# The last layer norm of a decoder layer's tail: from three engines to two VectorE passes

### What is the reference?

```python
x = x + attn(layernorm(x))                    # qkv, softmax over 1024 keys, out projection
x = x + xattn(layernorm(x), ctx)
xf = layernorm(x)                             # the input of the feed-forward part
mag = spline of the tile that the routing picks for the token
y = xf + mag * directions[tile] * output_scale
mu = y.mean(axis=-1); var = ((y - mu) ** 2).mean(axis=-1)
x = x + (y - mu) / jnp.sqrt(var + EPS_LN) * norm_gamma + norm_beta
```

### What was edited?

ACT's `norm` of the last norm goes away, and so do `norm_bias` there, `gamma` as a plain product and POOL's `x3`. In their place DVE makes two passes over each tile with `scalar_tensor_tensor`: `gamma` is now (y - mean) * gamma, which needs the mean alone, and `x3` is that times rstd plus the residual. ACT still takes Ln and Exp for the root, as a stage `root` of its own. A pair of tiles is now four DVE instructions of 128x256, each with both tensor operands in SBUF, where it was one DVE instruction of 128x512, two on ACT and one on POOL. In the list, all pairs' `gamma` come first, one pair a step, then all `x3`.

```diff
     plan.put("stats", j, 3)
     yield EARLY
-    plan.put("rstd", j, 3)
+    plan.put("root", j)
     for pair in range(nt // 2):
         yield LATE
-        plan.put("norm", j, 3, pair)
-        if pair:
-            plan.put("gamma", j, pair - 1)
-            plan.put("x3", j, pair - 1)
-    yield LATE
-    for pair in range(nt // 2 - 1, nt // 2):
         plan.put("gamma", j, pair)
+    for pair in range(nt // 2):
+        yield LATE
         plan.put("x3", j, pair)
     plan.put("store", j)
...
+            def last_root(j):
+                root(spaces[j], "root", j)
...
             def gamma_(j, pair):
-                tiles = spaces[j].b[:, 2 * pair:2 * pair + 2, :]
-                dve.wait_ge(*after("normed", "norm", j, 3, pair))
-                vector.tensor_tensor(tiles, tiles, gamma.unsqueeze(1).broadcast_to([P, 2, D]), ALU.mult).then_inc(S["gamma"])
+                space = spaces[j]
+                dve.wait_ge(*after("moments", "stats", j, 3))
+                for i in range(2 * pair, 2 * pair + 2):
+                    vector.scalar_tensor_tensor(out=space.b[:, i, :], in0=space.b[:, i, :], scalar=space.moments[:, i, 0:1],
+                                                in1=gamma[:, :], op0=ALU.subtract, op1=ALU.mult).then_inc(S["gamma"])
+
+            def x3(j, pair):
+                space = spaces[j]
+                dve.wait_ge(*after("gamma", "gamma", j, pair))
+                dve.wait_ge(*after("rstd", "root", j))
+                dve.wait_ge(*after("beta", "beta", j, pair))
+                for i in range(2 * pair, 2 * pair + 2):
+                    vector.scalar_tensor_tensor(out=space.b[:, i, :], in0=space.b[:, i, :], scalar=space.rstd[:, 0, i:i + 1],
+                                                in1=space.a[:, i, :], op0=ALU.mult, op1=ALU.add).then_inc(S["x3"])
...
-            def x3(j, pair):
-                pool.wait_ge(*after("gamma", "gamma", j, pair))
-                pair_op(pair, spaces[j].b, spaces[j].b, spaces[j].a, ALU.add).then_inc(S["x3"])
```

More of the change, by code:

```diff
@@ L113 @@
     "out_proj": {"out_proj": 1}, "residual_bias": {"residual_bias": 1}, "x1": {"x1": 1, "bn_stats": 1},
-    "stats": {"moments": NT_TIMES}, "rstd": {"ln_var": 1, "rstd": 1, "norm_bias": 1}, "norm": {"normed": 2},
+    "stats": {"moments": NT_TIMES}, "rstd": {"ln_var": 1, "rstd": 1, "norm_bias": 1}, "norm": {"normed": 2}, "root": {"ln_var": 1, "rstd": 1},
     "norm_T": {"norm_T": 1}, "output_bias": {"output_bias": 1}, "norm_ev": {"normT": 1},
@@ L126 @@
     "gathered_ev": {"small": 1}, "directions": {"directions": 1}, "spline": {"spline": 4}, "mag": {"mag": 4},
-    "y": {"y": 2}, "y_stats": {"bn_stats": 2}, "gamma": {"gamma": 1}, "beta": {"beta": 1}, "x3": {"x3": 1},
+    "y": {"y": 2}, "y_stats": {"bn_stats": 2}, "gamma": {"gamma": 2}, "beta": {"beta": 1}, "x3": {"x3": 2},
 }
@@ L1239, in norm @@
                     act.wait_ge(*after("norm_T", "norm_T", j, 1, KC - 1))
-                normalise(spaces[j], spaces[j].b if k == 3 else spaces[j].a, spaces[j].b, pair)
+                normalise(spaces[j], spaces[j].a, spaces[j].b, pair)
             def x_split(t, c):
@@ L1404, in _ @@
             stages = {
-                "x_rstd": x_rstd, "rstd": rstd, "x_norm": x_norm, "norm": norm, "x_split": x_split, "softplus": softplus, "k_split": k_split, "k_high": k_high, "q_split": q_split,
+                "x_rstd": x_rstd, "rstd": rstd, "root": last_root, "x_norm": x_norm, "norm": norm, "x_split": x_split, "softplus": softplus, "k_split": k_split, "k_high": k_high, "q_split": q_split,
                 "max_d": max_d, "scores": scores, "raw_out": raw_out_, "inv": inv, "k2T": k2T_, "norm_ev": norm_ev, "q2_ev": q2_ev,
@@ L1801, in _ @@
                 "cal_b": cal_b, "cal_d": cal_d, "cal_g": cal_g, "first_max": first_max,
-                "tile_scores": tile_scores, "mag": mag_, "y": y, "y_stats": y_stats, "gamma": gamma_,
+                "tile_scores": tile_scores, "mag": mag_, "y": y, "y_stats": y_stats, "gamma": gamma_, "x3": x3,
             }
@@ L1962, in _ @@
                 "residual_bias": (residual_bias, "residual_bias"), "output_bias": (output_bias, "output_bias"),
[L1963 removed]
+                "k2_block": (k2_block_, "k2_block"), "normal2": (normal2, "weights2"), "cal_e": (cal_e, "knot"),
                 "cal_h": (cal_h, "knot"), "pick_tiles": (pick_tiles, "picked"), "pick_one": (pick_one, "picked"),
```

### What did one profiled run look like?

One profiled execution on the slowest core, in us unless ns is written; L12 is line 12 of the kernel. 1 busy time (PEld: TensorE's weight loads), 2 busy tenths in 40 slices (PEclk: granted clock), 3 DMA queues, 4 the chain that ended last, 5 costly groups with the idle time before them and its releaser, 6 DMA issues.

```text
span 1898.8 us, 27587 instructions
## 1 busy us (share of the span) xinstructions
PE 1759.8 (93%) x9172; PEld 855.7 (45%) x9172; DVE 1142.3 (60%) x2736; ACT 1168.6 (62%) x1586; POOL 936.4 (49%) x870
## 2 busy tenths in 40 slices
PE   4999999999999999999999999999999999999973
PEld 2544453454544444354544445445454445444442
DVE  6565647566385755747466674756637575666454
ACT  3567756667566665666566675666756665667533
POOL 2345535555544554546644553554554455445623
PEclk7999999999999999999999999999999999999985
DMA  5200000100200000010200000010010000000000
GB/s 156 52 12 1 1 12 1 23 12 12 56 1 12 1 23 1 1 34 1 67 1 1 12 12 12 1 23 12 12 45 1 1 1 23 1 1 1 23 1 12
DMA packets 96607, 32.33 MB, mean 17 GB/s; under 512 B 76304, under 2 KB 90704, under 8 KB 96464
## 3 DMA queue, kind: packets, MB, share of 16 engines
q1 hardware_dynamic: 96464, 30.56, 7.7%
HBM read 13.48 MB, written 4.19 MB: 9 GB/s over the span
## 4 chain that ended last, share of the span: by engine, by line
PE 72%; DVE 11%; ACT 7%; issue 5%; POOL 4%; DMA 0%; POOLq 0%; ACTq 0%; DVEq 0%; SPq 0%
PE attended L1026 20%; PE key_scores L1007 18%; PE misc L936 7%; PE misc L1066 6%; PE max_scores L985 5%; PE misc L1036 3%; DVE relu L1554 2%; PE misc L1090 2%; ACT relu L1290 2%; PE misc L1122 2%; PE misc L1081 1%; ACT probs L1299 1%; PE misc L1111 1%; PE misc L941 1%; POOL prob_sum L1857 1%
## 5 line engine op out<-in xcount | busy, mean ns | idle before, releaser
L1299 ACT ACTIVATE probs<-key_scores 128x1024 f32<-128x1024 f32 x512 | 524.0, 1023 | 471.7 <-PE key_scores L1007 387.6
L1857 POOL TENSOR_TENSOR prob_sum<-prob_sum,probs 128x512 f32<-128x512 f32 x384 | 493.8, 1286 | 134.0 <-ACT probs L1299 110.1
L1026 PE MATMUL attended<-probs,values 128*64 128x512 f32 x2048 | 558.0, 617 | 0.1
L1554 DVE CUSTOM_DVE_ANT_0 relu<-max_scores,relu 128x512 f32<-128x512 f32 x512 | 332.9, 688 | 340.0 <-PE max_scores L985 339.0
L1007 PE MATMUL key_scores<-q_high,k_chain 64*128 64x512 f32 x2048 | 458.7, 444 | 18.9 <-ACT probs L1299 18.1
L1007 PEld LDWEIGHTS key_scores<-q_high,k_chain 64*128 64x128 f32 x2048 | 191.9, 184 | 459.9 <-issue 237.9
L1290 ACT ACTIVATE relu<-max_scores 128x1024 f32<-128x1024 f32 x256 | 261.0, 1019 | 24.7 <-PE max_scores L985 24.7
L1574 DVE TENSOR_TENSOR running_sum<-running_sum,probs 128x512 f32<-128x512 f32 x384 | 266.5, 694 | 12.8 <-ACT probs L1299 4.2
L1853 POOL TENSOR_TENSOR prob_sum<-probs 128x512 f32<-128x512 f32 x64 | 82.3, 1286 | 362.3 <-PE misc L1036 361.4
L985 PE MATMUL max_scores<-k_max,q_high 64*128 64x512 f32 x1024 | 212.3, 411 | 23.5 <-DVE row_max L1554 17.0
L1007 PE MATMUL key_scores<-q_low,k_chain 64*128 64x512 f32 x1024 | 203.2, 393 | 0.0
(11 more groups left out here) (415 smaller groups left out, 1961.0 us busy)
## 6 DMA issues: line engine op xcount, KB each, us to landing
k_chain<-k_chain SPq DMA_DIRECT2D x32, 256.0 KB, 3.5
shift_row<-row_max SPq DMA_DIRECT2D x512, 0.5 KB, 2.0
buf_a<-in_x SPq DMA_DIRECT2D x8, 512.0 KB, 4.0
k_max<-k_max SPq DMA_DIRECT2D x16, 256.0 KB, 3.4
x_in<-in_x SPq DMA_DIRECT2D x7, 512.0 KB, 4.3
out_x<-buf_b SPq DMA_DIRECT2D x7, 512.0 KB, 3.0
heads_out<-in_qkv_wT SPq DMA_DIRECT2D x1, 1536.0 KB, 8.6
wo<-in_o_wT SPq DMA_DIRECT2D x1, 1024.0 KB, 6.4
```

What stands on the lines that cost most here:

```text
L1026: tensor.matmul(attended[head * HD:(head + 1) * HD, :], values_of(b, g // 2)[:, kt, g % 2 * HD:(g % 2 + 1) * HD], prob_slot(u, kt, head), ...
L1299: scalar.activation(probs[(u * KT + kt) % len(probs)][:, :, :], key_scores[:, :, :], ACT.Exp).then_inc(S["exp"])
L1554: vector.tensor_tensor_reduce(out=relu[:, head, :], in0=max_scores[:, head, :], in1=relu[:, head, :], scale=1.0, scalar=-3.4e38, op0=ALU.a ...
L1857: gpsimd.tensor_tensor(prob_sum[1][:, :], prob_sum[1][:, :], probabilities, ALU.add).then_inc(S["prob_sum1"])
```

### How long did it take before?

| what | value |
|---|---|
| median of 3 runs | 1901.93 us (1900.57 to 1902.13) |
| the profiled execution's own time | 1900.59 us |
| its span | 1898.8 us, 27587 instructions |
| mean granted PE clock | 0.976 of full speed |
| PE busy | 1759.8 us, 93% of the span |
| ACT busy | 1168.6 us, 62% |
| DVE busy | 1142.3 us, 60% |
| POOL busy | 936.4 us, 49% |
| chain that ended last | PE 72%, DVE 11%, ACT 7%, issue 5%, POOL 4% |

### What was expected?

PE was taken to bound the kernel (busy 96% from 47 to 1780 us), so only its idle time counts. 3.15 - 1.2 + 1.0 + 2.1 = 5.05 us off the median of 1901.93 gave 1896.9 us, range 1892.5 to 1901.5.

### What happened to the run time?

The edit hardly moved the run time (-0.29%).

The changed kernel takes 1894.28 us in the median of 7 runs (1891.45 to 1896.22), the kernel before 1900.43 us beside it (7 runs, 1897.24 to 1902.13): ratio 0.9971, 95% interval 0.9961 to 0.9980. That is 6.2 us faster by the medians, 5.5 by the ratio, and between 3.8 and 7.4 by its interval. Against the median on which the forecast stood, 1901.93, 1896.9 was forecast, a gain of 5.05.

The account below looks back on a forecast made before the run.

Parts of the forecast that it names:

- A pass stands still until POOL's instruction is over: All 64 DVE passes: blocked while a POOL instruction runs, a pass ending 0.3 us after it; whoever asks first goes first.
- Tails 0, 2, 4: Last norms behind attention: exponential follows the root's Exp, PE's idle 1.14 us goes, 0.1 taken back; gain 1.05 us each.
- Tails 1, 3, 5: Last norms behind attention: passes take turns with POOL's queued sums, second row maxima come late; loss 0.4 us each.
- Tail 6: Last norm in the last unit: 0.8 at scores behind an exponential, 0.22 at PE's last sums; gain 1.0 us.
- The end: Program's end: store's DMA issued 1.85 us after the statistics instead of 4.05; gain 2.1 us, bounds 1.6 and 2.8.
- Nothing blocked: Rival: passes fall into POOL's gaps, tails 1, 3, 5 gain 0.5 each; 7.9 us in all, 1894.0; chance 0.15.
- POOL wins every turn: Rival in tails 1, 3, 5: loss 1.6 us each, 1.45 gained in all, 1900.5; chance 0.22.
- Only the end gains: Rival: in tails 0, 2, 4 PE waits for late row maxima, nothing stays; 1.9 us gained, 1900.0; chance 0.10.
- Slower because DVE is late: Rival: max_s of line 1554 late behind the passes in all six tails; 6.35 us lost, 1908.3; chance 0.08.

Follow-up runs that it names:

- experiment 4: Changed kernel with the passes of tails 1, 3, 5 cut to 128 of 256 columns; run once for its trace, time not compared.
- experiment 7: Changed kernel with two buffers by turns for GpSimd's sum, so no backlog gathers; 1886.08 against 1900.0 us for the kernel before, ratio 0.9928.
- experiment 1: Changed kernel with tails 0 to 6 in the old form, only the program's end changed; 1896.93 against 1899.57 us for the kernel before, ratio 0.9988.
- experiment 5: Kernel before with only the residual sum moved from GpSimd to VectorE, as one 128x512 instruction; 1907.22 against 1899.57 us, ratio 1.0041.

### Why the prediction came out as it did

- **A pass stands still until POOL's instruction is over: right, and shown** by experiment 4. The Trainium skill has the rule on its page "SBUF — State Buffer", section "Who interferes with whom": a DVE instruction with two SBUF inputs and a GpSimd one that reads SBUF exclude each other for a whole instruction, the first to issue going first. This trace agrees: passes of 128 columns and of 256 end alike, 0.1 to 0.3 us behind POOL's (in tail 1 of the changed kernel at 675.39 after 675.11), the DVE sums with one SBUF operand keep their 0.69, and POOL too is held up, as the last section shows. That it is POOL's backlog which costs tails 1, 3, 5 their time is shown by experiment 7, where these passes, in their old place, gain.
- **Tails 0, 2, 4: right, and 0.10 short.** 0.95 for 1.05. Experiment 5, which relieves GpSimd and not ScalarE, gains nothing there. The row maxima take back 0.17, forecast 0.1.
- **Tails 1, 3, 5: right mechanism, mis-sized.** The term "Loss 0.45, say 0.4" measured 0.56. The turns came as worked out: at tail 1 the changed kernel runs 3.91 us ahead (676.26 - 672.35), and with that its first row maxima behind the passes start at 678.17 + 3.91 = 682.08, forecast 682.1. PE's product begins at 683.43, forecast 683.4; the scores behind it at 684.87 and 687.01, forecast 684.75 and 686.9. So the step that failed is the last: from bank to scores PE needs 1.44, and I had taken 1.34 from the undisturbed step of the earlier trace rows (the row-max product itself is 0.50 long behind a wait, 0.40 in that step); to that comes that I rounded 0.45 down.
- **Tail 6: mis-sized.** "PE's last sums wait 0.22 for POOL" was read from PE's row. The wait is in the weight load ahead of it, 1.10 us, of which 0.36 is left: 0.74, and the lead grew by 0.73. The 0.8 for the scores measured 0.86.
- **The end: mis-sized by 0.3.** The 1.85 from statistics to DMA measured 1.86. But the second half's `y` began 0.25 earlier than the 1890.25 of the forecast (1883.12 + 6.88 = 1890.00): a pair of passes is 0.87 long, but the next instruction begins 0.78 after its start, and I had added 0.87 each time.
- **The rivals.** Nothing blocked: no, the blocked passes are in the rows. (Its sum has 1.6 for three times 0.5; with 1.5 it is 7.75, or 1894.2.) The time alone would not have told: 1894.28 is nearer to this rival than to 1896.9 and lies below the forecast's own 1895 to 1898.5, as the kernel before, too, ran 1.5 us faster beside the changed one than the 1901.93 that the forecast started from. The rows and leads decide. POOL wins every turn: no, but the third pass asked at 673.50 and POOL at 673.71, the margin of 0.2 that was forecast. Only the end gains: no, by experiment 1. Slower because DVE is late: not in this kernel, but experiment 5 is that rival, with 3.1 lost in each of three tails.

The errors of the terms, -0.3, -0.5, +0.6 and +0.3, nearly cancel. That the sum of 5.05 is closer to 5.13 than its parts are to theirs is luck.

### What carries over to other kernels?

Before moving work from GpSimd to VectorE, look at what GpSimd executes at that very place in the timeline: here an instruction with two SBUF operands cost what remained of GpSimd's instruction and more, whether it had 256 columns (up to 1.50 us) or 128 (up to 1.43). Where a backlog is in the way, move the work or dissolve the backlog: beside the 5.1 us of the change, four steps later gave 3.0 more by the leads, and one more buffer, with which GpSimd could start earlier, 5.9 more, of which 2.7 lie outside the tails. And a wait of PE is read at its weight load as well as at its product.

### What was not expected of the hardware?

An idle time of 1.13 us of PE left its granted clock at 1.00, in the stretch from 680 to 684 us of the changed kernel:

```profile
680.00:682.00 2.00, 2.00 (x14) 0.82 (x12) 2.00 (x4) 1.03 (x2) 0.89 (x1) 1.00 0.08 1
682.00:684.00 2.00, 2.00 (x14) 0.87 (x12) 1.85 (x6) 1.01 (x1) 0.85 (x1) 1.00 0.73 253
```

One of 1.80 us at the same place, in experiment 5, was followed by a clock of 0.50 from 682 to 684 us, and in the same way in tails 3 and 5. Row maxima that came 1.0 us later thus cost PE 3.1 in place of 0.56. The granted clock of that kernel lies at 0.972 to 0.975 in all its five runs, where the kernel before has 0.976 to 0.978 beside it, so the loss does not hang on one execution. But the same wait does not always bring the clock down. In the stretch from 113 to 122 us, shown with the result, PE's first product had waited 2.63 us in the kernel before, whose clock fell, and 2.62 in the changed one, whose clock stayed at 1.00. What decides it, these runs do not show:

```profile
114.51 0.80 PE L985 MATMUL max_scores<-k_max,q_high 64*128 64x512 f32 x2 [2.63 <-DVE row_max L1554]
```
```profile
114.24 0.49 PE L981 MATMUL max_scores<-k_max,q_high 64*128 64x512 f32 x2 [2.62 <-DVE row_max L1553]
```

And POOL is held up in its turn: in experiment 5, its sums beside the 128x512 instructions take 1.60 to 1.62 us in place of 1.28 to 1.30, while beside passes of 256 columns they take 1.33 to 1.39.
